# Layer 3: hand-made orders at its three joins, more evictions on ScalarE, finer weight splits and per-bank last sums

**Trace summary.** The page is one execution under the profiler, slowest core; times in us unless marked ns, Lnnn a source line. Parts: engine busy times, 40 slices in busy tenths (PEclk is TensorE's granted clock), DMA queues, the critical chain, the costliest instruction groups (busy, mean ns, idle before and its releaser), DMA issues.

```text
span 925.5 us, 18224 instructions
## 1 busy us (share of the span) xinstructions
PE 862.7 (93%) x6223; PEld 729.9 (79%) x6223; DVE 588.8 (64%) x1924; ACT 448.4 (48%) x1139; POOL 306.7 (33%) x376
## 2 busy tenths in 40 slices
PE   6999889999998978999999999879999999998798
PEld 5766668865564767999999999768989898998597
DVE  3777766566869675665666565855665565655564
ACT  3366642246766433545454545334454545454331
POOL 8266611136656332221222122241233223222210
PEclk9999989999999988999999999989999999999799
DMA  9400000010100001011201110301201120110001
GB/s 271 116 1 2 2 1 1 1 58 2 36 1 2 1 8 51 24 35 57 59 23 35 58 58 28 123 22 35 59 24 36 58 58 24 35 24 1 1 1 46
DMA packets 33577, 34.19 MB, mean 37 GB/s; under 512 B 3286, under 2 KB 32641, under 8 KB 33489
## 3 DMA queue, kind: packets, MB, share of 16 engines
q1 hardware_dynamic: 32144, 31.60, 11.1%
q0 software_dynamic: 1344, 1.44, 0.7%
HBM read 31.97 MB, written 1.05 MB: 36 GB/s over the span
## 4 chain that ended last, share of the span: by engine, by line
PE 65%; DVE 10%; issue 3%; POOL 2%; ACT 2%; DVEq 0%; ACTq 0%; POOLq 0%
PE bank L297 13%; PE bank L298 13%; PE bank L299 13%; PE bank L1433 6%; PE bank L1414 5%; DVE E L903 3%; PE bank L1420 3%; PE bank L1330 3%; PE bank L1340 2%; PE bank L1354 1%; DVE stats L928 1%; PE bank L1462 1%; PE bank L1464 1%; PE bank L1463 1%; PE bank L1310 1%
## 5 line engine op out<-in xcount | busy, mean ns | idle before, releaser
L732 POOL TENSOR_TENSOR E<-E,rs 128x256 f32<-128x256 f32 x128 | 79.0, 617 | 354.8 <-DVE rs L1154 354.8
L840 ACT ACTIVATE E<-bank,nm 128x129 f32<-128x129 f32 x256 | 92.1, 365 | 86.8 <-DVE nm L1148 85.9
L684 POOL TENSOR_TENSOR E<-E,nm 128x512 f32<-128x512 f32 x96 | 98.5, 1048 | 78.3 <-DVE nm L903 78.3
L741 ACT ACTIVATE PT<-bank 128x256 f32<-128x256 f32 (+1 forms) x130 | 50.3, 387 | 127.9 <-PE bank L1420 126.2
L903 DVE CUSTOM_DVE_ANT_0 E<-bank,mask 128x128 f32<-128x128 f32 x384 | 84.6, 285 | 16.7 <-PE bank L1330 16.7
L1154 DVE RECIPROCAL rs<-sum 128x2 f32<-128x2 f32 x128 | 21.2, 166 | 110.2 <-ACT E L840 110.1
L1433 PE MATMUL bank<-PT,v 128*128 128x128 f32 x512 | 81.3, 283 | 4.2 <-DVE v L1140 1.9
L1433 PEld LDWEIGHTS bank<-PT,v 128*128 128x128 f32 x512 | 74.4, 197 | 11.9 <-ACT PT L741 4.8
L1414 PE MATMUL bank<-kT,qT 128*128 128x129 f32 x512 | 78.5, 276 | 1.6 <-ACT qT L831 1.6
L297 PE MATMUL bank<-w_v,cT 128*128 128x256 f32 x256 | 77.6, 303 | 2.5 <-issue 1.6
L804 ACT ACTIVATE E<-E 128x512 f32<-128x512 f32 x96 | 59.3, 629 | 39.1 <-POOL E L684 39.1
(11 more groups left out here) (275 smaller groups left out, 2373.2 us busy)
## 6 DMA issues: line engine op xcount, KB each, us to landing
wst_q<-in_L_xattn_wq_dram SPq DMA_DIRECT2D x16, 256.0 KB, 2.8
wst_k<-in_L_xattn_wk_dram SPq DMA_DIRECT2D x16, 256.0 KB, 3.5
wst_v<-in_L_xattn_wv_dram SPq DMA_DIRECT2D x16, 256.0 KB, 3.6
wo_st<-in_L_xattn_wo_dram SPq DMA_DIRECT2D x16, 256.0 KB, 3.8
v_row<-in_L_xattn_bv_dram SPq DMA_DIRECT2D x16, 128.0 KB, 3.5
bias_v_row<-in_L_xattn_bias_v_dram SPq DMA_DIRECT2D x16, 128.0 KB, 4.2
oz<-in_ctx_dram SPq DMA_DIRECT2D x2, 512.0 KB, 9.4
x_all<-in_x_dram SPq DMA_DIRECT2D x2, 512.0 KB, 11.4
```

Of the source, the lines that this page charges most:

```text
L684: nc.gpsimd.tensor_tensor(E[:, t % SLOTS], E[:, t % SLOTS], nm[:, t % SLOTS, :, None].broadcast_to([P, 4, P]), ALU.subtract).then_inc(S["s ...
L732: nc.gpsimd.tensor_tensor(e, e, rs3[:, G % EXPS, 0:nb, None].broadcast_to([P, nb, P]), ALU.mult).then_inc(N["P_ready"], 1)
L840: last = nc.scalar.activation(E3[:, G % EXPS, b, :], Sb[G % 2][:, b * T3:(b + 1) * T3], ACT.Exp, scale=SCALE3, bias=nm3[:, G % EXPS, b:b + ...
```

**Old kernel.**

| | before |
|---|---|
| time, median of three runs | 926.34 us |
| profiled execution: its own time / its span | 927.27 us / 925.5 us |
| TensorE busy, share of the span | 862.7 us, 93% |
| VectorE / ScalarE / GpSimd busy | 588.8 / 448.4 / 306.7 us |
| mean granted TensorE clock | 0.976 |
| TensorE in 420 to 560 us (units within the first attention) | busy 140.00 of 140.00 us, clock 1.00 |
| one unit there, by the chain (633.06 to 648.74 us) | 15.68 us |
| GpSimd's half of one F3 / ScalarE's half | 2.39 us / 1.06 us |
| one eviction of keys on VectorE / of turned rows on ScalarE | 0.66 us / 0.79 us |

**Reference program.**

```python
def _cross_attention(q_in, kv_in, wq, bq, wk, bk, wv, bv, wo, bo, bias_k, bias_v):
    ...
    kh = jnp.concatenate([kh, jnp.broadcast_to(bias_k, (b, 1, H, K))], axis=1)
    vh = jnp.concatenate([vh, jnp.broadcast_to(bias_v, (b, 1, H, K))], axis=1)
    logits = jnp.einsum('bqhk,bthk->bhqt', qh, kh) / scale
    weights = jax.nn.softmax(logits, axis=-1)
    ctx = jnp.einsum('bhqt,bthk->bqhk', weights, vh).reshape(b, q_len, H * K)
    return ctx @ wo + bo
...
x = x + _cross_attention(layer_norm(x), xf_1, ...)
x = x + _cross_attention(layer_norm(x), xf_2, ...)
h = layer_norm(x)
return x + gelu(h @ w_fc1 + b_fc1) @ w_fc2 + b_fc2
```

**Change tried.** The three lists of the joins are replaced; each now covers two or three whole units, which unit_order no longer makes. In the middle and last one, moments (m4) stand behind the output of their own half of the rows and not behind both. The keys of the units in JOIN_1 and JOIN_2 (10 evictions) leave PSUM on ScalarE and not on VectorE. For the turned rows (h3) ScalarE writes for the second of the two column blocks both the high part and the full row; VectorE keeps the full row of the first block and both subtractions. F3 is cut into 8 parts of half the size, one inside each of the units 18 to 25, in place of 4 parts behind the units 19, 21, 23 and 25. In the last step, the first of the two banks of sums is added to x when its own products are done.

```diff
+SPLIT3_AT = {18 + n: n for n in range(8)}
...
+        if n == 3 and u in SPLIT3_AT:
+            put("F3", (0, SPLIT3_AT[u]))
...
-JOIN_1 = (two("ctx2", 1) + [("q3", 0, (1, 0)), ("o2", 1, 0), ("o2", 1, 1), ("S3", 0, (0, 0)), *two("m3", 1), ("n3", 1, 0), *two("g3", 1), ("S3", 0, (1, 0)), ("P3", 0, (0, 0)),
...
+JOIN_1 = (two("ctx2", 1) + [("q3", 0, (1, 0)), ("o2", 1, 0), ("m3", 1, 0), ("o2", 1, 1), ("m3", 1, 1), ("n3", 1, 0), ("S3", 0, (0, 0)),
+          ("k3", 0, (0, 1)), ("S3", 0, (1, 0)), *two("g3", 1), ("k3", 0, (1, 1)), ("P3", 0, (0, 0)), *two("y3", 1), ("v3", 0, 2), ("P3", 0, (1, 0)),
+          ("T3", 0, (0, 0)), *norm4(0, 1), ("W3", 1, 1), ("v3", 0, 3), ("PV3", 0, (0, 0)), ("T3", 0, (1, 0)), ("S3", 0, (0, 1)), ("PV3", 0, (1, 0)),
+          *scaled4(0, 1), ("S3", 0, (1, 1)), ("P3", 0, (0, 1)), ("k3", 1, (0, 0)), ("T3", 0, (0, 1)), ("P3", 0, (1, 1)), ("PV3", 0, (0, 1)),
+          ("k3", 1, (1, 0)), ("T3", 0, (1, 1)), ("h3", 0, (1, 0)), ("h3", 0, (1, 1)), ("W3", 1, 2), ("WO3", 0, 0), ("row3", 1, 0), ("PV3", 0, (1, 1)),
+          ("v3", 1, 0), ("q3", 0, (0, 1)), ("bias3", 0, 1), ("out3", 0, 0), ("S3", 0, (0, 2)), ("P3", 0, (0, 2)), ("q3", 0, (1, 1)), ("W3", 1, 0),
...
 JOIN_2 = [("S3", 7, (0, 2)), ("T3", 7, (1, 1)), ("P3", 7, (0, 2)), ("k3", 8, (0, 0)), ("PV3", 7, (1, 1)), ("k3", 8, (1, 0)), ("W3", 8, 0), ("row3", 8, 0),
-          ("S3", 7, (1, 2)), ("T3", 7, (0, 2)), ("P3", 7, (1, 2)), ("out3", 7, 0), ("PV3", 7, (0, 2)), ("out3", 7, 1), *norm4(1, 0),
-          ("S3", 7, (0, 3)), ("T3", 7, (1, 2)), ("P3", 7, (0, 3)), ("v3", 8, 0), ("PV3", 7, (1, 2)), ("v3", 8, 1),
-          ("S3", 7, (1, 3)), ("T3", 7, (0, 3)), ("P3", 7, (1, 3)), *scaled4(1, 0), ("k3", 8, (0, 1)), ("PV3", 7, (0, 3)), ("k3", 8, (1, 1)), ("W3", 9, 1),
-          ("T3", 7, (1, 3)), ("v3", 8, 2), ("PV3", 7, (1, 3)), ("h3", 1, (0, 0)), ("h3", 1, (0, 1)), ("bias3", 1, 0), ("v3", 8, 3), ("W3", 9, 2),
-          ("q3", 8, (0, 0)), ("out3", 7, 2), ("S3", 8, (0, 0)), ("q3", 8, (1, 0)), ("out3", 7, 3), ("P3", 8, (0, 0)), *norm4(1, 1),
-          ("S3", 8, (1, 0)), ("T3", 8, (0, 0)), ("P3", 8, (1, 0)), ("S3", 8, (0, 1)), ("PV3", 8, (0, 0)), ("T3", 8, (1, 0)), ("P3", 8, (0, 1)), *scaled4(1, 1),
-          ("S3", 8, (1, 1)), ("PV3", 8, (1, 0)), ("k3", 9, (0, 0)), ("T3", 8, (0, 1)), ("P3", 8, (1, 1)), ("row3", 9, 0), ("WO3", 8, 0),
-          ("h3", 1, (1, 0)), ("h3", 1, (1, 1)), ("bias3", 1, 1), ("k3", 9, (1, 0)), ("PV3", 8, (0, 1)), ("T3", 8, (1, 1)), ("q3", 8, (0, 1)), ("PV3", 8, (1, 1)),
-          ("q3", 8, (1, 1))]
-JOIN_3 = [("S3", 15, (0, 2)), ("T3", 15, (1, 1)), ("P3", 15, (0, 2)), ("k3", 15, (1, 1)), ("PV3", 15, (1, 1)), ("S3", 15, (0, 3)), ("T3", 15, (0, 2)),
-          ("P3", 15, (0, 3)), ("q3", 15, (1, 1)), ("out3", 15, 0), ("out3", 15, 1), *norm4(2, 0), ("PV3", 15, (0, 2)), ("S3", 15, (1, 2)), ("T3", 15, (0, 3)),
...
+          ("S3", 7, (1, 2)), ("T3", 7, (0, 2)), ("P3", 7, (1, 2)), ("out3", 7, 0), ("m4", 1, (0, 0)), ("PV3", 7, (0, 2)), ("out3", 7, 1), ("m4", 1, (0, 1)),
+          ("S3", 7, (0, 3)), ("T3", 7, (1, 2)), ("P3", 7, (0, 3)), ("n4", 1, 0), ("v3", 8, 0), ("PV3", 7, (1, 2)), ("v3", 8, 1),
+          ("S3", 7, (1, 3)), ("T3", 7, (0, 3)), ("P3", 7, (1, 3)), *scaled4(1, 0), ("k3", 8, (0, 1)), ("PV3", 7, (0, 3)), ("h3", 1, (0, 0)), ("h3", 1, (0, 1)),
+          ("k3", 8, (1, 1)), ("T3", 7, (1, 3)), ("v3", 8, 2), ("PV3", 7, (1, 3)), ("bias3", 1, 0), ("v3", 8, 3), ("W3", 9, 1),
+          ("q3", 8, (0, 0)), ("out3", 7, 2), ("m4", 1, (1, 0)), ("q3", 8, (1, 0)), ("S3", 8, (0, 0)), ("out3", 7, 3), ("m4", 1, (1, 1)), ("n4", 1, 1),
+          ("S3", 8, (1, 0)), ("P3", 8, (0, 0)), ("P3", 8, (1, 0)), ("S3", 8, (0, 1)), ("k3", 9, (0, 0)), ("T3", 8, (0, 0)), ("P3", 8, (0, 1)),
+          ("S3", 8, (1, 1)), ("k3", 9, (1, 0)), *scaled4(1, 1), ("P3", 8, (1, 1)), ("PV3", 8, (0, 0)), ("T3", 8, (1, 0)), ("PV3", 8, (1, 0)),
+          ("T3", 8, (0, 1)), ("row3", 9, 0), ("h3", 1, (1, 0)), ("h3", 1, (1, 1)), ("W3", 9, 2), ("PV3", 8, (0, 1)), ("T3", 8, (1, 1)), ("WO3", 8, 0),
+          ("v3", 9, 0), ("PV3", 8, (1, 1)), ("q3", 8, (0, 1)), ("bias3", 1, 1), ("out3", 8, 0), ("S3", 8, (0, 2)), ("P3", 8, (0, 2)), ("q3", 8, (1, 1)),
+          ("W3", 9, 0), ("out3", 8, 1), ("S3", 8, (1, 2)), ("T3", 8, (0, 2)), ("P3", 8, (1, 2)), ("v3", 9, 1), ("PV3", 8, (0, 2)), ("S3", 8, (0, 3)),
+          ("T3", 8, (1, 2)), ("P3", 8, (0, 3)), ("q3", 9, (0, 0)), ("PV3", 8, (1, 2)), ("S3", 8, (1, 3)), ("T3", 8, (0, 3)), ("P3", 8, (1, 3)),
+          ("q3", 9, (1, 0)), ("PV3", 8, (0, 3))]
+JOIN_3 = [("S3", 15, (0, 0)), ("T3", 14, (1, 3)), ("P3", 15, (0, 0)), ("k3", 15, (0, 1)), ("PV3", 14, (1, 3)), ("S3", 15, (1, 0)), ("P3", 15, (1, 0)),
...
+          ("m4", 2, (0, 0)), ("out3", 15, 1), ("m4", 2, (0, 1)), ("n4", 2, 0), ("k3", 15, (1, 1)), ("S3", 15, (0, 3)), ("T3", 15, (0, 2)), ("P3", 15, (0, 3)),
+          ("q3", 15, (1, 1)), ("PV3", 15, (0, 2)), ("T3", 15, (0, 3)), ("S3", 15, (1, 2)), ("P3", 15, (1, 2)), *scaled4(2, 0), ("S3", 15, (1, 3)),
+          ("P3", 15, (1, 3)), ("PV3", 15, (0, 3)), ("h3", 2, (0, 0)), ("h3", 2, (0, 1)), ("T3", 15, (1, 2)), ("PV3", 15, (1, 2)), ("T3", 15, (1, 3)),
+          ("PV3", 15, (1, 3)), ("bias3", 2, 0)]
...
-            order += [("out3", 15, 2), ("out3", 15, 3), *norm4(2, 1)]
+            order += [("out3", 15, 2), ("m4", 2, (1, 0)), ("out3", 15, 3), ("m4", 2, (1, 1)), ("n4", 2, 1)]
...
-SPLIT3_AT = {19: 0, 21: 1, 23: 2, 25: 3}
...
+KEYS_ON_ACT = {step[1:] for step in JOIN_1 + JOIN_2 if step[0] == "k3"}
...
-             "q3": "A", "k3": "V", "v3": "V", "out3": "V", "up4": "A"}
+             "q3": "A", "k3": None, "v3": "V", "out3": "V", "up4": "A"}
...
-            raw, dst = (fc_st, fcw) if i < 2 else (pj_st, pjw)
-            part = slice(i, i + 1) if i < 2 else slice(4 * i - 8, 4 * i - 4)
-            return raw[:, part], dst[:, 0, part], dst[:, 1, part]
+            if i < 4:
+                part = (i // 2, slice(i % 2 * TOK, i % 2 * TOK + TOK))
+                return fc_st[(slice(None),) + part], fcw[(slice(None), 0) + part], fcw[(slice(None), 1) + part]
+            part = slice(2 * i - 8, 2 * i - 6)
+            return pj_st[:, part], pjw[:, 0, part], pjw[:, 1, part]
...
+                        if kt:
+                            if H3_AT[step] >= KT:
+                                act.wait_ge(N["h_low"], H3_AT[step] - KT + 1)
+                            nc.scalar.activation(turned3[:, kt], Tb[n % 2][:, :], ACT.Identity, bias=col(LN3[h][1], kt), scale=col(LN3[h][0], kt))
                         nc.scalar.activation(hT3[:, 0, kt, half * TOK:(half + 1) * TOK], Tb[n % 2][:, :], ACT.Identity, bias=col(LN3[h][1], kt),
                                              scale=col(LN3[h][0], kt)).then_inc(S["T_act"], 1)
...
+                    elif what == "k3" and step[1:] in KEYS_ON_ACT:
+                        n = A_AT[step]
+                        hh, j = i
+                        act.wait_ge(S["A_full"], n + 1)
+                        if h:
+                            act.wait_ge(N["S_full"], GROUP_AT[h - 1, (hh, 2 * j + 1)] + 1)
+                        nc.scalar.activation(kT3[:, hh, j * NB:(j + 1) * NB, 0:P], Ab[n % 2][:, :].rearrange("p (b t) -> p b t", b=NB), ACT.Identity,
+                                             bias=const(1, h, hh)).then_inc(S["A_act"], 1)
...
-                        done3[0] += 1
-                        dve.wait_ge(S["T_act"], read_by(T_FILLS, n + 1, "A"))
-                        nc.vector.tensor_scalar(turned3[:, kt], Tb[n % 2][:, :], col(LN3[h][0], kt), col(LN3[h][1], kt), ALU.mult, ALU.add
-                                                ).then_inc(N["low_ready"], 1)
-                        dve.wait_ge(N["low_ready"], done3[0])
-                        nc.vector.tensor_tensor(low, turned3[:, kt], high.bitcast(F32), ALU.subtract).then_inc(S["T_dve"], 1)
+                        if kt == 0:
+                            dve.wait_ge(S["T_act"], read_by(T_FILLS, n + 1, "A"))
+                            nc.vector.tensor_scalar(turned3[:, kt], Tb[n % 2][:, :], col(LN3[h][0], kt), col(LN3[h][1], kt), ALU.mult, ALU.add
+                                                    ).then_inc(S["T_dve"], 1)
+                            dve.wait_ge(S["T_dve"], read_by(T_FILLS, n + 1, "V"))
+                        else:
+                            dve.wait_ge(S["T_act"], read_by(T_FILLS, n + 1, "A"))
...
-                        dve.wait_ge(S["A_full"], n + 1)
                         if h:
                             dve.wait_ge(N["S_full"], GROUP_AT[h - 1, (hh, 2 * j + 1)] + 1)
-                        nc.vector.tensor_scalar(kT3[:, hh, j * NB:(j + 1) * NB, 0:P], Ab[n % 2][:, :].rearrange("p (b t) -> p b t", b=NB),
-                                                const(1, h, hh), None, ALU.add).then_inc(S["A_dve"], 1)
+                        if step[1:] not in KEYS_ON_ACT:
+                            dve.wait_ge(S["A_full"], n + 1)
```

(56 more changed lines are left out.)

**Estimate beforehand.** TensorE never waits within layer 3's attentions, so joins, weight splits and the end bound the gain: 8 (join idle) + 2 (clock) + 2.5 (splits) + 0.6 (end), about 13 us, giving 913 us; predicted 913.5 us, range 904 to 922 us.

**Effect.** Change in run time: -1.1%.

The changed kernel takes 916.19 us, median of five runs (915.11 to 920.96), against 926.34 us before (the same median with two more runs, 924.13 to 927.07); the ratio is 0.9891, 95% interval 0.9869 to 0.9912. So about 10.2 us are gone, 1.1%; 913.5 us was forecast.

The account below looks back on a forecast made before the run.

Parts of the forecast that it names:

- That time can come only from the joins, the splits and the end: Layer 3: TensorE never waits within the attentions, so only joins, weight splits and the end can give time, about 13 us.
- Joins: 8 us of idle time and 2 us of clock: Three joins of layer 3: about a third of 26 us TensorE idle time back, 8 us, plus 2 us of clock.
- the forecast's own mechanism: Joins: keys of 0.66 us and one turned row of 0.73 us per half leave VectorE, the row from its serial chain.
- Splits: 2.5 us back: Units with weight splits: four splits cost 3.0 us; GpSimd's part, halved from 2.39 us, fits a group's slack, 2.5 us back.
- End: 0.6 us: Kernel's end: the first of two sums of 0.69 us moves under the last products, 0.6 us back.
- The way to the other side: Keys and rows on ScalarE delay exponents, three new lists each open 3 us of waits: 932 us; slower given 0.07.

**Why the prediction was right in its total and wrong in two of its terms.**

The forecast was 913.5 us, 12.8 us faster, and the kernel became 10.2 us faster, to 916.19 us.

The main cause of the outcome is the way the turned rows leave PSUM. With that edit alone (ScalarE writes the full row of the second column block, and a bank counts as free when it has been evicted) the old kernel takes 917.19 us, ratio 0.9901 (0.9886 to 0.9915), which the interval of the whole change, 0.9891 (0.9869 to 0.9912), does not tell from it. The joins are 5.2, 2.2 and 1.7 us shorter in that kernel; of these 9.2 us, 4.5 us are TensorE's idle time and 4.7 us its busy time, as the same products ran at a higher clock in that execution. The edit is two things at once, a row less on VectorE and the earlier release of the bank; no run has either of them alone in the old orders, so how the gain divides between them is open.

**That time can come only from the joins, the splits and the end.** Right. The joins gave 6.1, 3.1 and 1.1 us and the MLP with the end 1.4 us; the units between them did not move (188.3 us between the first two joins in both kernels).

**Joins: 8 us of idle time and 2 us of clock.** Right in the sum, 10 forecast and 10.4 measured (6.7 idle, 3.7 clock), but not in where it comes from. The forecast saw VectorE as the busier engine of the middle join, by one stretch of it (16.74 of 20 us against TensorE's 16.40; in the next it is 14.64 of 25 against 19.74). It counted a turned row of 0.73 us per half off VectorE's chain and the keys' evictions of 0.66 us, and put the rest on the earlier moments of the new orders. Three things came out otherwise, so that the sum fits partly by luck:

- No gain by the keys is shown: with all ten back on VectorE the three joins take 168.1 us together, against 168.2 us in the changed kernel.
- The turned rows brought more than 0.73 us per half. In part it is the forecast's own mechanism: with the rows' edit alone, a value projection of the first join that starts when VectorE has evicted keys behind its turned rows waits 0.78 us instead of 1.62, and the query projections of the middle join wait 3.4 us instead of 4.5 for the rows' low parts. In part it is a term that the forecast put at nothing, though the diff shows it: the old code released the PSUM bank only when VectorE's subtraction had ended, an operation that no longer reads the bank. The next transposes waited for that, 2.1 us in the first and 2.5 us in the last join, in waits that the profile lists under "issue"; with the edit alone they wait not at all and 0.9 us. The subtraction ends 1.0 and 1.6 us after the eviction there (347.81 to 348.80 us, 865.78 to 867.34 us), and that is an estimate of what the release by itself gives at these waits. In the changed kernel the last join's new order puts the transposes so close behind the rows that they wait 2.8 us again, now for the eviction itself.
- The new orders paid little. With the old orders and all else as changed, the first and last joins are as short (68.9 and 36.2 us) as in the changed kernel (69.3 and 36.8 us). The middle one takes 68.2 instead of 62.2 us there, but 63.0 us with the old orders and the rows' edit alone; idle time in these three is 9.8, 8.5 and 9.4 us, so most of the 6 us is the clock of one execution, 0.87 against 0.95, and its cause is open. Over the three joins TensorE is idle for 26.9 and 26.4 us in these two kernels with the old orders and for 24.3 us in the changed one. One reason for so little is a new wait: the new orders put the split of the next value weights behind the turned rows and the value projection in front of the queries, so that TensorE waits 2.5 and 3.7 us for it. With that split moved in front of the turned rows, nothing else changed, the kernel takes 909.56 us, 6.6 us less.

The parts do not add up: the rows' edit alone gives 8.8 us (917.19 against 925.95 us), new orders, splits, last sums and the earlier release without the moved evictions 5.5 us (921.18 against 926.70 us), all together 10.2 us. Both remove the transposes' wait of 2.1 us in the first join, and in both executions the clock of that join is 0.95 instead of 0.89.

**Splits: 2.5 us back.** This step failed: nothing came back, nine units took 144.09 us before and 144.11 us after. The forecast took the cost of a split as GpSimd's 2.39 us, which halved should fit into a group's slack. It does fit: the waits for GpSimd in that stretch are gone. But the new place in the list puts ScalarE's copy (0.62 us) in front of the eviction of the queries that the next unit's scores need; units of 15.7 and 16.4 us in turn (one split in two units) became units of 15.77 and 16.14 us in turn (one in each; the first two take 16.60 and 16.10 us). With the eight splits moved behind the query projections the stretch takes 142.04 us and the kernel 913.20 us: 2.1 of the 2.5 us that were forecast come back in the stretch, by an edit that the change did not have. The Trainium skill, "Perfetto Trace Analysis", section "Optimizing Scalar/DVE Operations", says that where ScalarE or VectorE are not saturated but cause bubbles on other engines, breaking up instructions may let work finish sooner. Here halving with the new place gave nothing in that stretch, 144.09 against 144.11 us, and another place in the order gave 2.1 us.

**End: 0.6 us.** Right by the trace: from the start of the last product to the end of the last addition 1.68 us passed before (921.04 to 922.72 us) and 1.01 us after (915.44 to 916.45 us), 0.67 us less. The rest of the 1.4 us from the MLP to the end is busy time at another clock, 0.97 against 0.96.

**The way to the other side,** that keys and rows on ScalarE delay the exponents and new waits eat the gain, came true in part. No wait of TensorE for exponents stands among the joins' waits. But the new orders did open new waits, 2.5 and 3.7 us for the value weights, and ScalarE holds new ones at the splits, where the forecast had not looked, and, by the profile's naming, in the last join. The removed waits outweighed them.

**What to carry to other kernels.**

Signal a PSUM bank free from the last instruction that reads it, not from the end of the chain behind it, and look for such a chain where a transpose waits under "issue". When an order is rewritten by hand, read for each product which step of each other engine's list it now stands behind: one weight split in the wrong place ate most of what these orders had to give, and a split cut in half costs as much as before if its copy lands in front of an eviction that the next scores need. Read idle time and clock apart: with the rows' edit alone 4.5 us of idle time went and the joins became 9.2 us shorter, but the clock of one execution is no fixed price of a gap, as the last section shows.

**What was not expected of the hardware.**

**VectorE's subtraction slows down while GpSimd adds.** In the middle join of the changed kernel VectorE (first two lines) and GpSimd (third) run at the same time:

```profile
613.99 2.37 DVE L1150 TENSOR_TENSOR hT<-turned,hT 128x512 fp32r<-128x512 f32 x2
616.28 1.75 DVE L1153 TENSOR_TENSOR w_v<-wst_v,w_v 128x512 fp32r<-128x512 f32 x1
...
614.01 3.47 POOL L730 TENSOR_TENSOR x_all<-x_all,rows 128x512 f32<-128x512 f32 x2
```

In the first join the same additions are over before the subtractions begin:

```profile
350.56 1.29 DVE L1150 TENSOR_TENSOR hT<-turned,hT 128x512 fp32r<-128x512 f32 x2
351.77 0.68 DVE L1153 TENSOR_TENSOR w_v<-wst_v,w_v 128x512 fp32r<-128x512 f32 x1
...
347.47 2.50 POOL L730 TENSOR_TENSOR x_all<-x_all,rows 128x512 f32<-128x512 f32 x2
```

Two subtractions take 2.37 us instead of 1.29, the weights' low part 1.75 instead of 0.68, the additions 3.47 instead of 2.50. All three read two operands from SBUF, while the eviction from PSUM just ahead takes 0.81 us in both places. The Trainium skill, "SBUF — State Buffer", section "Who interferes with whom", says that a VectorE instruction with two SBUF inputs contends with a GpSimd instruction that reads SBUF; the trace agrees, 0.68 against 1.75 us. That moving the addition away would shorten the middle join was not tried.

**The clock's share.** TensorE runs at one of two levels, 1.2 or 2.4 GHz (in the kernel before, a product of 512 columns takes 0.43 us at 334.37 us and 0.23 us at 368.39 us), and the mean granted clock of the first join was 0.89 before, 0.95 in the changed kernel and 1.00 with the value weights split first, where the idle time was 10.98, 7.55 and 6.40 us. The first join's length fell by 10.0 us from first to last, and 5.4 us of that is the shorter busy time of the same products. In the middle join 9.8 us of idle time went with 0.87 in one order and 10.7 us with 0.95 in another, so the sum of the gaps alone does not fix the clock. Nor does the wait in front of a piece of work: behind the same 1.62 us in the first join, the same 22 products ran at 0.66 in the kernel before and at 1.00 with keys and rows back on VectorE (windows view):

```profile
314.40:319.42 5.02, 5.02 (x22) 4.31 (x22) 1.24 (x3) 0.40 (x1) 0.00 (x0) 0.66 0.00 0
...
314.39:317.87 3.48, 3.47 (x22) 2.92 (x22) 1.24 (x3) 0.40 (x1) 0.00 (x0) 1.00 0.00 0
```

Those 1.5 us are part of the first join's length before. What fixes the clock was not settled.
